# Attention of two layers in pairs of score tiles on the two halves of TensorE's array, with transposes in the score banks and the batch loop written out

### What is the reference?

```python
# layer 0 attention, 16 heads of 16
scores = einsum('bhsd,bhnd->bhsn', Q, K) / SCALE
topk_scores, topk_indices = top_k(scores, 32)
context = einsum('bhsk,bhskd->bhsd', softmax(topk_scores), sel_V)
x = x + context @ Wo.T + bo
# layer 0 mixture of experts: top 2 of 8, hidden 352, and a shared expert
x = x + moe_forward(layernorm(x), ...)
# layer 1 attention
attn = softmax(einsum('bhqd,bhkd->bhqk', rope(Q), rope(K)) / scale)
x = x + einsum('bhqk,bhkd->bhqd', attn, V) @ W_o.T
# layer 1: both operands rounded to a six-bit grid in blocks of 32
x = x + quantised(layernorm(x)) @ quantised(weight).T + bias
```

### Which lines change?

- A score matmul of layer 0 or 1 contracts over 64 rows, four heads of 16. The masked query operand has 4 x 100 columns in each of two halves instead of 8 x 100, and two tiles that lie on the two halves of the partitions (and of TensorE's array) are issued back to back. Three pieces of 128 rows of each of the four head groups make 12 tiles; the 16 rows that are left of each group make the 13th, contracted over 128 rows twice.
- The banks of scores are two pairs, S0 and S1, each [128, 2, 512]; TB is gone. The transposes of a pair are written into the bank pair that its scores came from. Exponentials wait in four buffers E instead of two.
- ScalarE copies a pair's transposed weights in one instruction, and VectorE takes the negated maximum of a pair of layer 1's tiles in one.
- The order of the work in a step is by pairs, in groups of four ticks. The loop is written out: all 20 steps are straight code, and all semaphore targets are constants.

```diff
-            for j in range(FIRST_STEP, LOOP_FIRST):
-                step(Step(None, j))
-            with eng.Fori(1, LOOP_PAIRS + 1) as i:
-                step(Step(i, LOOP_FIRST - 2))
-                step(Step(i, LOOP_FIRST - 1))
-            for j in range(LOOP_FIRST + 2 * LOOP_PAIRS, LAST_STEP + 1):
-                step(Step(None, j))
+            for j in range(FIRST_STEP, LAST_STEP + 1):
+                step(Step(j))
...
-        S0 = [pb("S0a"), pb("S0b")]
-        S1 = pb("S1")
-        TB = pb("TB")
+        S0 = ctx.enter_context(nc.psum_tensor("S0", [P, 2, 512], F32))
+        S1 = ctx.enter_context(nc.psum_tensor("S1", [P, 2, 512], F32))
...
+            def scores(ps, QB, QL, K, t):
+                if t == NT - 1:
+                    n = rows_of(t)
+                    for c in range(KC):
+                        last = mm(ps[0:n, 0:KEYS], QL[:, c, :], K[:, c, :], start=(c == 0), stop=(c == KC - 1))
+                    return last
+                grp, piece = place_of(t)
+                c, p0 = grp // 2, grp % 2 * GP
+                return mm(ps[0:P, 0:KEYS], QB[p0:p0 + GP, c, piece * P:(piece + 1) * P], K[p0:p0 + GP, c, :])
+
+            def scores0(b, g):
+                if g in (0, PIECES):
+                    pe.wait_ge(qb0_ready, b.n(KC, 2 if g else 1))
+                wait(pe, s0_read, b.n(NT, 2 * g))
+                wait(pe, e0_ready, b.n(NT, 2 * g))
+                wait(pe, pt0_ready, b.n(NG, g - 1))
+                for t in tiles_of(g):
+                    scores(S0[:, t % 2, :], QB0, QL0, K0[b.par], t).then_inc(s0_full, 1)
+
+            def transposes(ps, src_of, g, full):
+                for t in tiles_of(g):
+                    n = rows_of(t)
+                    if n != P:
+                        settle()
+                    for c in range(NKC):
+                        last = nc.tensor.transpose(ps[:, t % 2, c * P:c * P + n], src_of(t)[0:n, c * P:(c + 1) * P], ident[0:n, 0:n])
+                last.then_inc(full, 1)
+
+            def transposes0(st, g):
+                b, now = st.batch(0 if g < NG - 1 else 1), st.batch(0)
+                if b:
+                    if now:
+                        u = 2 * (g + 2 if g < NG - 1 else 1)
+                        pe.wait_ge(s0_read, now.n(NT, min(u, NT)))
+                        pe.wait_ge(e0_ready, now.n(NT, min(u, NT)))
+                    pe.wait_ge(w0_ready, b.n(NT, min(2 * g + 2, NT)))
+                    transposes(S0, lambda t: WT[t % 2], g, t0_full)
...
+            def scores1(st, g):
+                b = st.batch(2)
+                if g in (0, PIECES):
+                    pe.wait_ge(qb1_ready, b.n(KC, 2 if g else 1))
+                    pe.wait_ge(k1_ready, b.n(KC, 2 if g else 1))
+                if st.batch(0):
+                    wait(pe, pt1_ready, b.n(NG, g))
...
+                for t in tiles_of(g):
+                    last = scores(ps[:, t % 2, :], QB1, QL1, K1, t)
+                last.then_inc(s1_full, 1)
...
+                    g, r = k // 4, k % 4
+                    if r == 3 and att1 and att0:
+                        transposes1(st, g)
                     if mid and k == FIRST_UP:
                         expert_up(st, 0)
                     work(st, k)
...
+                    if r == 0 and att1 and (att0 or g == 0):
+                        scores1(st, g)
+                    if r == 1:
+                        transposes0(st, g - 1 if g else NG - 1)
+                    if r == 2:
+                        if g == NG - 1 and prep:
+                            A.wait_read(pe, st, "k0b")
+                            scores0(prep, 0)
+                        if g < NG - 1 and att0:
+                            scores0(att0, g + 1)
...
+            def read_weights(ps, PT, g):
+
+                src = ps[:, :, 0:KPAD].rearrange("p t (c n) -> p t c n", c=NKC)
...
+                return nc.scalar.activation(dst, src, ACT.Copy)
...
-                    dve.wait_ge(s1_full, att1.n(NT, t + 1))
-                    nc.vector.tensor_reduce(nb1[0:n, t:t + 1], s1_bank(st, t)[0:n, 0:KEYS], AX.X, ALU.max, negate=True).then_inc(nb1_ready, 1)
+                if att1 and h % 8 == 3:
+                    g = h // 8
+                    n, m = rows_of(2 * g), len(tiles_of(g))
+                    dve.wait_ge(s1_full, att1.n(NG, g + 1))
+                    nc.vector.tensor_reduce(nb1[0:n, 2 * g:2 * g + m], s1_banks(st, g)[0:n, 0:m, 0:KEYS], AX.X, ALU.max, negate=True).then_inc(nb1_ready, 1)
```

More of the change, by code:

```diff
@@ L25 @@
 VW = HD + 1
[L26 to L30, removed]
+HPG = 4
+NGR = NH // HPG
+GP = HPG * HD
+GROWS = HPG * TOK
+PIECES = GROWS // P
+REST = GROWS - PIECES * P
+HALF = 2 * PIECES
 TOPK_ROUNDS = 4
@@ L47, with __init__ @@
 NQ = NH // PER_Q
+QUADS = [(0, 4, 1, 5), (8, 12, 9, 13), (2, 6, 10, 14), (3, 7, 11, 15)]
+QUAD_OF_PAIR = {1: 0, 4: 1, 5: 2, 6: 3}
 class Batch:
-    def __init__(self, i, off):
-        self.i, self.off, self.par = i, off, off % 2
+    def __init__(self, off):
+        self.off, self.par = off, off % 2
     def n(self, per_batch, more=0):
[L59 to L63, removed]
+        return self.off * per_batch + more
 class Step:
-    def __init__(self, i, off):
-        self.i, self.off = i, off
+    def __init__(self, off):
+        self.off = off
     def batch(self, lag):
         b = self.off - lag
-        return Batch(self.i, b) if self.i is not None or 0 <= b < BATCH else None
-FIRST_STEP, LOOP_FIRST, LOOP_PAIRS, LAST_STEP = -1, 3, 6, 18
+        return Batch(b) if 0 <= b < BATCH else None
+FIRST_STEP, LAST_STEP = -1, 18
 def wait(eng, sem, value):
-    if not isinstance(value, int) or value > 0:
+    if value > 0:
         eng.wait_ge(sem, value)
@@ L94, in before @@
         n = 0
-        lo = LOOP_FIRST if step.i is not None else step.off
-        for j in range(FIRST_STEP, lo):
+        for j in range(FIRST_STEP, step.off):
             n += sum(0 <= j - lag < BATCH for _, lag in self.plan)
@@ L100, in before @@
                 break
[L101 to L105, removed]
+            n += 0 <= step.off - lag < BATCH
+        return n
     def wait_free(self, eng, step, use):
@@ L166, in attention_ffn_kernel @@
         R = [sb(f"R{n}", [P, KEYS]) for n in range(NR)]
-        E = [sb(f"E{n}", [P, KEYS]) for n in range(2)]
+        E = [sb(f"E{n}", [P, KEYS]) for n in range(4)]
         ER = [sb(f"ER{n}", [P, KEYS]) for n in range(2)]
@@ L234, in attention_ffn_kernel @@
         scale_ready, y_ready, binade_ready, xd_ready, x4_ready = sem("scale_ready"), sem("y_ready"), sem("binade_ready"), sem("xd_ready"), sem("x4_ready")
[L236 to L248, removed]
+        plan_a, plan_b = [], []
         plan_a += [("v1_0", 1), ("cx1T", 3), ("cx0T", 1), ("v1_1", 1), ("k1b", 1), ("xn1T", 1), ("sh_up", 1), ("v0_1", -1), ("q0", -1),
@@ L253, in attention_ffn_kernel, with tiles_of, place_of @@
                    ("v0_2", -1), ("v0_0", -1), ("xqT", 3), ("ff", 3)]
[L254 to L258, removed]
         A = Bank(sem("bank_a_full"), sem("bank_a_read"), plan_a)
         B = Bank(sem("bank_b_full"), sem("bank_b_read"), plan_b)
-        T = Bank(sem("bank_t_full"), sem("bank_t_read"), plan_t)
         def rows_of(t):
             return LAST_ROWS if t == NT - 1 else P
-        def quads_of(t):
-            done = lambda u: (ROWS if u == NT - 1 else (u + 1) * P) // (PER_Q * TOK)
-            return range(done(t - 1) if t else 0, done(t))
+        def tiles_of(g):
+            return range(2 * g, min(2 * g + 2, NT))
+        def place_of(t):
+            return 2 * (t // HALF) + t % 2, t % HALF // 2
         def turned(C):
@@ L283, in nb0_of, with s1_banks, e1_of, ebuf @@
             return nb0[0:rows_of(t), turn(t):turn(t) + 1]
[L285 to L291, removed]
+        def s1_banks(st, g):
+            return S1 if st.batch(0) or g % 2 == 0 else S0
+        def e1_of(st, t):
+            return E1[t % 2] if st.batch(0) or t // 2 % 2 == 0 else WT[t % 2]
+        def ebuf(b, t):
+            return (b.par + t // 2) % 2 * 2 + t % 2
         EARLY = [("wq0", W["wq0"]), ("wk0", W["wk0"]), ("wv0", W["wv0"]), ("bq0", bq0), ("bk0", bk0), ("ident", ident), ("headmask", headmask)]
@@ L365, in step @@
             def step(st):
-                first = st.i is None and st.off
+                first = st.off
                 b = st.batch(-1)
@@ L369, in step @@
                     if st.batch(0):
-                        before = Step(st.i, st.off - 1)
+                        before = Step(st.off - 1)
                         if before.batch(1):
@@ L388, in step @@
                     sp.dma_start(WQW[0].rearrange("p (c k) -> p c k", c=KC), a["w_ff"].rearrange("(c p) k -> p c k", p=P)).then_inc(wff_loaded, 16)
-                if first == 0 and st.i is None:
+                if first == 0:
                     for part in range(MOE_STAGES):
@@ L426, in step @@
                     settle()
-                    sp.dma_start(out[b.dram()], X4[b.par][:]).then_inc(stored, 16)
```

(157 more changed lines are left out.)

153 lines of the change are left out of this document (51 added, 102 removed).

### What does the profiler show before the change?

The page is one execution under the profiler, slowest core; times in us unless marked ns, Lnnn a source line. Parts: engine busy times, 40 slices in busy tenths (PEclk is TensorE's granted clock), DMA queues, the critical chain, the costliest instruction groups (busy, mean ns, idle before and its releaser), DMA issues.

```text
span 1221.9 us, 28583 instructions
## 1 busy us (share of the span) xinstructions
PE 1018.1 (83%) x8388; PEld 698.7 (57%) x8388; DVE 1018.9 (83%) x3185; ACT 752.4 (62%) x1690; POOL 757.4 (62%) x1096
## 2 busy tenths in 40 slices
PE   4567889898988989799888989889898988988874
PEld 2335556565655656465665656566565656565642
DVE  2888988999979898899979899798979999896333
ACT  1554657576756667576665757566675767675641
POOL 3635645675757757576765767476675758575551
PEclk9688999999999999999999999899999999999986
DMA  6400000001000000100000010000000010000000
GB/s 199 148 21 28 17 19 27 17 14 36 15 22 29 20 17 17 34 14 20 29 22 17 17 33 14 22 29 21 28 17 22 14 36 14 8 26 8 14 8 7
DMA packets 25869, 34.17 MB, mean 28 GB/s; under 512 B 3395, under 2 KB 23147, under 8 KB 25707
## 3 DMA queue, kind: packets, MB, share of 16 engines
q1 hardware_dynamic: 25706, 32.18, 8.7%
HBM read 22.97 MB, written 1.64 MB: 20 GB/s over the span
## 4 chain that ended last, share of the span: by engine, by line
PE 63%; issue 10%; DVE 10%; ACT 8%; POOL 6%; DMA 1%; SPq 0%; DVEq 0%; ACTq 0%; POOLq 0%; another core or an unknown queue 0%
PE PA L441 16%; PE PB L441 12%; PE S L441 9%; PE TB L478 9%; PE C L441 6%; PE S0a L441 5%; PE S0b L441 5%; DVE V L1112 4%; DVE R L1133 3%; ACT E L922 2%; POOL WT L1204 2%; ACT XE L851 2%; ACT PT L760 1%; POOL QB L1190 1%; ACT XNT L760 1%
## 5 line engine op out<-in xcount | busy, mean ns | idle before, releaser
L1133 DVE MATCH_REPLACE8 R<-V,R 128x361 f32<-128x361 f32 (+1 forms) x624 | 318.6, 517 | 0.0
L1112 DVE MAX8 V<-R 128x8 f32<-128x361 f32 (+1 forms) x624 | 300.3, 518 | 2.5
L1204 POOL TENSOR_TENSOR WT<-E,ER 128x361 f32<-128x361 f32 (+1 forms) x208 | 197.5, 954 | 124.8 <-ACT ER L782 93.6
L760 ACT ACTIVATE PT<-TB 128x384 f32<-128x384 f32 (+1 forms) x416 | 198.4, 477 | 94.6 <-PE TB L478 93.4
L441 PE MATMUL S<-K,QB 128*128 128x361 f32 (+1 forms) x424 | 169.2, 488 | 11.4 <-POOL K L1248 5.6
L1042 DVE TENSOR_REDUCE nb<-S 128x1 f32<-128x361 f32 (+1 forms) x196 | 101.4, 517 | 81.8 <-PE S L441 81.8
L1218 POOL TENSOR_SCALAR nb<-V 128x1 f32<-128x1 f32 (+1 forms) x208 | 37.7, 190 | 160.2 <-DVE V L1112 151.7
L478 PE MATMUL TB<-ident_sb,WT 128*128 128x128 f32 (+1 forms) x624 | 105.2, 278 | 36.5 <-POOL WT L1204 36.0
L782 ACT ACTIVATE ER<-R,nb 128x361 f32<-128x361 f32 (+1 forms) x208 | 122.9, 595 | 14.8 <-issue 13.6
L478 PE MATMUL TB<-ident_sb,E 128*128 128x128 f32 (+1 forms) x624 | 106.6, 280 | 25.4 <-ACT E L922 23.4
L922 ACT ACTIVATE E<-S,nb 128x361 f32<-128x361 f32 (+1 forms) x196 | 110.3, 563 | 19.6 <-DVE nb L1042 18.0
(11 more groups left out here) (165 smaller groups left out, 2198.8 us busy)
## 6 DMA issues: line engine op xcount, KB each, us to landing
ctxT<-in_ctxT SPq DMA_DIRECT2D x32, 361.0 KB, 3.2
KS<-KP SPq DMA_DIRECT2D x32, 180.5 KB, 2.1
PT<-in_w_up SPq DMA_DIRECT2D x4, 704.0 KB, 5.9
PT<-in_w_down SPq DMA_DIRECT2D x8, 256.0 KB, 3.8
Xin<-in_x SPq DMA_DIRECT2D x16, 100.0 KB
QR<-QR SPq DMA_DIRECT2D x32, 50.0 KB, 1.8
out<-X SPq DMA_DIRECT2D x16, 100.0 KB
PT<-in_w_down SPq DMA_DIRECT2D x8, 96.0 KB, 4.0
```

The costliest lines, as they stand in the source:

```text
L760: last = nc.scalar.activation(dst, src, func if bias is None else ACT.Identity, **({} if bias is None else {"bias": bias}))
L1112: ins = nc.vector.max(out=V8[0:n, q, r, :], in_=src)
L1133: ins = nc.vector.match_replace(out=r_of(t)[0:n, :], in_to_replace=V8[0:n, q, r, :], in_values=src, imm_value=GONE)
L1204: nc.gpsimd.tensor_tensor(WT[q][0:n, 0:KEYS], E[q][0:n, :], ER[q][0:n, :], ALU.subtract).then_inc(w0_ready, 1)
```

### What were the times without the change?

| | before |
|---|---|
| median of three runs | 1223.5 us (1222.07 to 1224.62) |
| the profiled execution's own time | 1223.95 us |
| its span | 1221.9 us |
| TensorE busy | 1018.1 us (83%) |
| VectorE busy | 1018.9 us (83%) |
| ScalarE busy | 752.4 us (62%) |
| GpSimd busy | 757.4 us (62%) |
| TensorE's granted clock, mean | 0.956 |

### Faster or slower?

Change in run time: +2.7%.

The changed kernel takes 1256.46 us (median of four, 1251.44 to 1264.3) against 1224.06 us of the kernel before in the same rounds: a ratio of 1.0274, 95% interval 1.0245 to 1.0303. It is slower by about 32 us, where 77 us less were forecast.

What follows compares the result with a forecast made beforehand. VectorE was taken as the fullest engine, TensorE close behind, neither full, as they hand work to each other. Savings of 19 + 13 + 40 + 5 = 77 us gave 1147 us, between 1112 and 1188, with chance 0.90 for faster.

Steps and rivals of the forecast that it cites:

- The loop: At the loop's return in the steady part: writing it out removes pauses of about 3.1 us, some six times, 19 us.
- The merged maximum: VectorE's reductions: 13 a batch become 6 of twice the width and one narrow, saving 0.8 us a batch, 13 us.
- The scores: Score matmuls: 7 to 11 us a batch off TensorE, of which VectorE's waits give back 2.5, 40 us in all.
- The way to a slower end: Shared score banks: VectorE stands still 1 us more at each of 7 pairs, 16 batches: 112 us; chance of slower 0.07.
- The ends: Last batches, layer 1 running without layer 0 beside it: 5 us shorter, as pairs halve the handovers.

### Why was the prediction wrong?

The main cause of the slowdown is TensorE's clock, which the order by pairs lets fall in almost every batch: matmuls that only keep TensorE busy in its waits brought the time from 1256.46 to 1232.67 us, 24 of the 32 us by which the change is slower. In full, the loop written out gives back 16 us, and all the rest of the change, called the pairs here, costs about 50: 24 are the clock, and by the traces most of what is left lies in the first two batches and at the end. The forecast gain from shorter scores did not appear in a batch even with the clock up.

**The loop: right.** I took 19 us for the pauses at the loop's return; with the loop alone written out the kernel took 1205.65 us against 1221.91, 16 us less. The Trainium skill, "Runtime: NRT & Kernel Launch", section "Instruction fetch mechanics", says that a taken branch whose target is not at hand costs a fetch before execution goes on; the traces agree as far as they show, with pauses of about 3 us at the returns (16.5 us in five for TensorE) and none without the loop.

**The merged maximum: right in size, and visible only where VectorE is full.** I took 13 us. Reductions for layer 1 held 107.8 us of VectorE's busy time before (101.4 and 6.4) and 93.6 after, 14 us less. No run tested it alone.

**The scores: the step that failed.** I took 7 to 11 of 23 us a batch off TensorE, and said that of this VectorE gets back 2.5 us a batch from its waits, 40 us in all. TensorE's part is right: the scores' busy time fell from 365 to 230 us, 8.4 us a batch. VectorE's part failed: a batch in which the clock does not fall takes 68.8 us, and 68.3 with the loop alone written out, so instead of 2.5 us less it is 0.5 us more. I had used an average over the step. In the first four of the seven pairs of a batch VectorE is busy 100% of the time, so a faster TensorE there shortens nothing and only makes TensorE wait. In the last two pairs TensorE is the fullest engine, and there its work did not shrink: 18.6 us against 17.3. More of the weighted sums of the values came to lie there (1.88 us against 0.80 in the last pair), the thirteenth tile went from 0.82 to 1.43 us in each layer, and in the sixth pair TensorE waits 1.35 us for exponentials and 0.36 us for a copy, waits that the kernel with the loop alone written out does not have. The 1.8 us gained in five pairs are lost in two, which grow by 2.3. This is read from the traces of the two kernels; no run has the shorter scores without the pairs. That the scores' time counts at all is shown: issuing all of them twice added 163 us to TensorE's busy time and 79 us to the total.

**The clock: left out.** The forecast put it at nothing: a lighter TensorE counted as slack alone. Its waits now come close together, for the copy that frees the bank and for both of GpSimd's subtractions of a pair, and the granted clock falls from 2.4 to 1.2 GHz for 7 to 10 us in ten of the eleven batches 5 to 15, within the third pair. In batches 5 to 14 that pair then takes 12.3 to 14.4 us instead of 10.6. Eight matmuls a batch that nobody reads, put into those waits, brought the time from 1256.46 to 1232.67 us; batches 4 to 14 together fell from 782.5 to 760.5 us, and the third pair took 10.6 us in each. This is the largest part of the pairs' loss, and an experiment took it away again. The Trainium skill, "TensorE: Matmul & The Clock Gate", section "Part 1: The HAM clock gate", has throttling as the default state, which activity releases; that filler work holds the clock agrees with it.

**The way to a slower end: right time by coincidence, other mechanism in the main.** I named 1260 us, by VectorE standing still 1 us more at every pair while scores wait for exponentials, transposes and copy. That does not happen at every pair: in a batch with the clock up, VectorE is busy throughout in four of seven. VectorE's waits ahead of its first pass over a tile of layer 0 did rise, from 24 us of waiting for scores in the whole run to 71, but to 46 with the gaps filled, and its waits for scores ahead of layer 1's maxima fell, from 94 us to 67 (73 with the gaps filled). And where layer 0's transposes had banks of their own, in the first two batches, these took 127.1 us, as with shared banks. Such a wait is dear in principle: added once per tile of layer 1 to the kernel before with its loop written out, it cost 136 us. In the changed kernel it comes once per pair. It matters as one of the two waits at which the clock falls, and the sixth pair, 1.1 us longer with waits for exponentials and copy, is the one place in a batch with the clock up where the forecast mechanism shows.

**The ends: wrong sign, and in part open.** I took 5 us less for the last batches. By the profiled executions, with times from VectorE's first pass over the first tile:

| us | loop alone written out | changed | changed, gaps filled |
|---|---|---|---|
| up to the first pass | 23.6 | 22.8 | 23.3 |
| batches 0 and 1 | 119.7 | 130.4 | 127.0 |
| batches 2 and 3 | 140.0 | 135.9 | 138.1 |
| batches 4 to 14 | 751.7 | 782.5 | 760.5 |
| batch 15 to the end | 165.9 | 178.1 | 181.5 |
| span | 1200.9 | 1249.7 | 1230.4 |

Some 10 us at the start and 12 at the end are lost to the pairs. At the start, banks of their own for layer 0's transposes did not change it. Filler matmuls in step 1 brought the second batch from 62.9 us at a mean granted clock of 0.85 to 58.7 at 0.94, where it is with the loop alone written out (58.3 at 0.94): some 4 us there go with the clock, by one execution. The first batch stayed at 67.4 us against 61.5. From 23 to 91 us of the changed kernel TensorE waits 31.4 us ahead of transposes for GpSimd's subtractions, and 21.8 with the loop alone written out; no run tested whether this is the loss. Filler matmuls in step 16 changed the end by no more than it varies between runs, and what loses the 12 us there is not settled.

### What carries over to other kernels?

Before counting what a faster engine gives back, split a step into its stages and ask in each which engine is busy throughout: here TensorE's saving lay where VectorE was full, and where TensorE was the fullest its work had grown or it waited. Work that is taken off TensorE can cost its clock, as it did here; compare the granted clock of equal stretches, and put filler matmuls into the waits to see what it is worth. Time a bundled change part by part: the loop alone gave 1.4%, and the rest of the change hid it.

### What did the runs show of the hardware that was not expected?

The clock fell although TensorE's single waits ahead of it were short. In one batch of the changed kernel TensorE waited 1.84 us and then, within the next 8 us, 0.57 and 1.26 us; it was busy for 2.14 of the last 3.5 us, and the clock fell 0.3 us into the next wait, which lasted 1.52 us. The mean granted clock varies from run to run, and the time with it: the four runs of the changed kernel took 1251.44, 1252.69, 1260.23 and 1264.3 us at mean granted clocks of 0.920, 0.919, 0.908 and 0.907.

Two score tiles over 64 rows each, issued back to back on the two halves of the array, take 0.88 us from the first's start to the second's end, at full clock. Two over 128 rows took 1.43 us so, in the kernel before; the pair takes 0.62 of that.

```profile
22.48 0.83 PE L441 MATMUL S0a<-K,QB 128*128 128x361 f32 x2
23.14 0.77 PE L441 MATMUL S0b<-K,QB 128*128 128x361 f32 x2
```
